# A top-p attention kernel: the turned attention matrix is stored in 256-byte pieces, and three small steps change places

## The chip, the cores and the metric

The kernel runs on one core of a Trainium2 chip. The metric is the device time of one execution in microseconds (us). Before the change three runs took 2835.29, 2838.84 and 2841.28 us; their median, 2838.84, is the time to compare with. The profile shown below is of one further execution.

## The reference

The input is x (4096 rows of 256), and adj (4096 x 4096, mostly zero, held dense). With h = relu(layernorm(x)) the layer computes, in 32-bit floats:

```python
R = (adj + I) / rowsum(adj + I)
Xf = Xa = h;  Z = 0
for n in range(2):
    q, k = Xa @ W1.T @ W2.T, Xa @ W3.T          # 64 columns each
    probs = softmax(q @ k.T)                     # 4096 x 4096
    A = probs kept up to a cumulated 0.9, largest first, rows scaled to sum 1
    Xf, Xa = R @ Xf, A @ Xa
    Z += Xf @ U1[n].T + Xa @ U2[n].T
return x + layernorm(h + Z) * g + b
```

A row keeps its largest probabilities until their sum reaches 0.9. The kernel finds for each row the smallest probability that it keeps, without sorting the row.

## The kernel before, in words

Each step treats 32 tiles of 128 rows; over the two steps these are tiles 0 to 63. A row of logits, 4096 wide, fills one of three buffers E. The steps are software pipelines: a loop over bodies b, each of which holds other stages of the tiles b − 1 to b + 3, written out by hand in the program of each engine. Nothing is planned by a compiler: the order in the code is the order on each engine, and semaphores tie the engines together.

**PE** (`body`, L654 on) does, per body: two chunks of 1024 logits of tile b + 2, the pieces `a[0]` and `a[1]` of the adjacency product, in step 0 the projections of the posts (`project`), the first half of the attention product of tile b − 1 (`attention(n, b - 1, 0)`, L611), two logits chunks of tile b + 3, the second half of the attention, and the pieces `a[2]` and `a[3]`, between which in step 0 stand the transposes `turn_posts` (L631). In the middle of a step each of the four is two pieces; a piece is 256 KB of adj and four matmuls of 128 x 128 weights (each of which the profile counts twice).

**ACT** (`body`, L731 on) evaluates a row's guess of the threshold three times (first, middle, last), each evaluation being two passes over 4096 elements: `relu_sum` (L713) and `sign_sum` (L720). It also computes the exponentials, copies posts out of PSUM, and in step 0, last in its body, copies the finished attention sum out of `psA` (L786) with its scale `al`. That copy signals `mixed_ready`, for which `turn_posts` and the next tile's attention wait. `turn_posts` puts its results into PSUM, from which ACT copies them to `xT` (L746) behind `sign_sum` of the last evaluation of the next body.

**DVE** (`body`, L1102 on) takes the logits out of PSUM, lists the probabilities below the threshold in M (`list_below`, L891), selects the eight largest of each segment, finds the smallest kept one, and zeroes what is not kept in E (`keep`, L975, a half at a time). A flag over all rows tells whether a row needs a correction: it is gathered by `gather_blocks` and `gather_all` and read into a register by `gathered`, on which DVE branches. In the next body `turn` (L1092) transposes E into M in blocks of 32 x 32, a half at a time.

**SP** issues every DMA, in one order. A DVE transpose turns within 32 partitions only, so M goes through HBM (`t_s`) and comes back as AT with the partitions in the right order: `store_turned` (L349) writes a half, `load_turned` (L359) reads it in four DMAs of 32 partitions each. In `body` (L362 on) stand ahead of them the adjacency pieces that have a free slot in a ring of six, for which SP waits until PE has used the old ones (`adj_used`, L318); then come the two stores, the loads of both halves, more adjacency pieces, the next q, and in step 0 the stores of z, k, q and v.

**POOL** computes the next thresholds from ACT's sums.

In M as it is before, element r of a block of 32 goes to column `h*2048 + a*512 + r*16 + j`: a step of 16 elements, 64 bytes, for the transpose's writes. PE reads the weights of its attention matmuls out of AT with the same step (`lhs`, L596). A store of a half moves whole rows of 8 KB, a load moves pieces of 2 KB.

Of the kernel before, what the change touches and what calls it, by code (L numbers as in the profile page):

```python
# [14 lines left out]
P = 128  # L15
# [29 lines left out]
def adj_preln_kernel(nc, x_d, adj_d, w1_d, w2t_d, w3t_d, u1t_d, u2t_d, g_d, b_d, out_d):  # L45
# [20 lines left out]
    with ExitStack() as ctx:  # L66
# [10 lines left out]
        k_s = scratch("k_s", (NT, P, P))  # L77
        v_s = scratch("v_s", (NT, P, D))
        z_s = scratch("z_s", (NT, P, D))
        t_s = scratch("t_s", (2, 2, 4, P // 4, 4, 512))  # L80

        XA = sb("XA", [P, NT, W])
        XB = sb("XB", [P, NT, D])
# [107 lines left out]
        powers_ready = [sem(f"powers_ready{i}") for i in range(3)]  # L191
        step_ready = [sem(f"step_ready{i}") for i in range(2)]
        thr_ready = sem("thr_ready")
        turned = sem("turned")
        al_ready = sem("al_ready")
        attn_read = sem("attn_read")
# [98 lines left out]
        def _(sp):  # L295
# [47 lines left out]
            def store_turned(G, h):  # L343

                sp.wait_ge(turned, 2 * G + h + 1)
                if G >= 2:

                    sp.wait_ge(at_in[h][G % 2], 64 * (G // 2))
                sp.dma_start(t_s[G % 2, h].rearrange("b c a x -> (b c) (a x)"),  # L349
                             M[:, h * HALF:(h + 1) * HALF]).then_inc(m_stored[h], 16)  # L350

            def load_turned(G, h):

                sp.wait_ge(m_stored[h], 16 * (G + 1))
                if G > 0:

                    sp.wait_ge(attn_read, 2 * (G - 1) + h + 1)
                for a in range(4):
                    sp.dma_start(AT[32 * a:32 * a + 32, h * HALF:(h + 1) * HALF].rearrange("c (b x) -> c b x", b=4),  # L359
                                 t_s[G % 2, h, :, :, a, :].rearrange("b c x -> c b x")).then_inc(at_in[h][G % 2], 16)  # L360

            def body(n, b):  # L362
                G = n * NT + b
# [163 lines left out]
        def _(pe):  # L527
# [65 lines left out]
                                                X_adj[:, jt, :], start=False, stop=(jt == NT - 1))  # L593
                    last.then_inc(adj_used, 1)

            lhs = AT[:, :].rearrange("p (h m j) -> p h j m", h=2, j=CH)  # L596

            def attention(n, t, h):

                G = n * NT + t  # L600
                pe.wait_ge(at_in[h][G % 2], 64 * (G // 2 + 1))
                if h == 0:
                    if n == 0 and t > 0:
                        pe.wait_ge(mixed_ready, t)
                    elif n == 1 and t == 0:
                        pe.wait_ge(v_in, 16)
                    elif n == 1:
                        pe.wait_ge(h_done, t)
                for j in range(CH):
                    jt = h * CH + j  # L610
                    last = nc.tensor.matmul(psA[:, 0:D], lhs[:, h, j], XA[:, jt, 0:D],  # L611
                                            start=(jt == 0), stop=(jt == NT - 1))
                last.then_inc(attn_read, 1)

# [39 lines left out]
            def body(n, b):  # L654
                j = first_piece[n, b]
                a = places(n, b)
                if tile(b + 2):
                    logits(n, b + 2, 2)
                    logits(n, b + 2, 3)
                adjacency(j, a[0])  # L660
                adjacency(j + a[0], a[1])
                if n == 0 and has_event(b - 1):
                    project(b - 1)
                if tile(b - 1):
                    attention(n, b - 1, 0)
                if tile(b + 3):
                    if n == 0 and b == -3:
                        pe.wait_ge(first_lo, NG)
                    if n == 1 and b == -3:
                        pe.wait_ge(k_in, 32)  # L670
                    pe.wait_ge(q_in[(b + 3) % 2], 16 * (n * NT // 2 + (b + 3) // 2 + 1))
                    logits(n, b + 3, 0)
                    logits(n, b + 3, 1)
                if tile(b - 1):
                    attention(n, b - 1, 1)
                adjacency(j + a[0] + a[1], a[2])
                if n == 0 and has_event(b):
                    turn_posts(b)
                adjacency(j + a[0] + a[1] + a[2], a[3])

            for n in range(STEPS):
                for b in range(FIRST_BODY, LAST_BODY + 1):
# [3 lines left out]
        def _(act):  # L686
# [44 lines left out]
            def body(n, b):  # L731
                G = n * NT + b

                if tile(b):
                    relu_sum(n, b, LAST)
                if tile(b + 1):
                    powers(n, b + 1, FIRST)
                if tile(b):
# [39 lines left out]
                if r is not None and r < NT:  # L778

                    act.wait_ge(scales_ready, r + 1)  # L780
                    nc.scalar.activation(y1_t[:], psR[:, 0:D], ACT.Copy, scale=rs[:, r:r + 1]).then_inc(adj_taken, 1)
                if n == 0 and tile(b - 1):

                    act.wait_ge(attn_read, 2 * G)
                    act.wait_ge(al_ready, G)
                    nc.scalar.activation(xa_t[:], psA[:, 0:D], ACT.Copy, scale=al[(G - 1) % 4]).then_inc(mixed_ready, 1)  # L786

            for n in range(STEPS):
                for b in range(FIRST_BODY, LAST_BODY + 1):
                    body(n, b)  # L790
# [2 lines left out]
        def _(v):  # L793
# [155 lines left out]

            def gather_all():  # L950

                V.tensor_reduce(anyi[0:1, 0:1], anyf[0:1, :], AX, ALU.max)

            def gathered():

# [129 lines left out]
                    v.nop()  # L1085
                v.nop()

            turned_to = M[:, :].rearrange("p (h a r j) -> p h j a r", h=2, a=4, j=CH)

            def turn(G, h):  # L1090

                V.transpose(turned_to[:, h], E[G % 3][:, h * HALF:(h + 1) * HALF].rearrange(  # L1092
                    "p (j a r) -> p j a r", j=CH, a=4)).then_inc(turned, 1)

            def take_logits(n, t, c):

# [5 lines left out]
            def body(n, b):  # L1102
# [47 lines left out]
                if tile(b):  # L1150
                    if G > 0:

                        v.wait_ge(m_stored[0], 16 * G)
                    else:
                        v.wait_ge(q_stored, 32 * NG)
                    v.wait_ge(thr_ready, G + 1)
                    list_below(G, 0)
                    fence()
                    segments(0, SEGS // 2)
# [21 lines left out]
                                    ALU.subtract).then_inc(kq_ready, 1)  # L1181
                if tile(b):
                    if G > 0:
                        v.wait_ge(m_stored[1], 16 * G)
                    list_below(G, 1)
                    fence()
                    above(G)
                    segments(SEGS // 2, SEGS)
                    fence()
                    rounds()  # L1190
                    smallest_kept(p)
                    V.scalar_tensor_tensor(ekeep, bad, 0.0, estar, ALU.is_equal, ALU.mult)
                    V.scalar_tensor_tensor(flag_a[:, 0:1], bad, OPEN, tie, ALU.mult, ALU.add)
                    fence()
                    V.transpose(flag_b[:], flag_a[:])
                    keep(G, ekeep, 0)
                    fence()
                    gather_blocks()
                    fence()
                    gather_all()  # L1200
                    fence()
                    flag = gathered()
                    keep(G, ekeep, 1)
                    with v.If(flag > 0):
                        fence()
                        with v.If(flag > int(OPEN) - 1):
                            slow(G)
                        with v.Else():
                            drop_last(G)
                        v.nop()  # L1210
                    with v.Else():
                        v.nop()
                    v.nop()
# [32 lines left out]
```

## Time and profile before

| | |
|---|---|
| median of three runs | 2838.84 us (2835.29 to 2841.28) |
| the profiled execution | 2839.54 us, span 2837.8 us |
| busy share of the span: PE, PE weight loads, DVE, ACT, POOL | 85%, 74%, 82%, 65%, 36% |
| mean granted TensorE clock | 0.925 of full speed |
| DMA engines: mean rate, bytes | 161 GB/s, 458 MB |
| stores of M: DMAs, size, median from issue to landing | 128, 1024 KB, 5.2 us |
| loads of AT | 512, 256 KB, 6.9 us |
| the chain that ended last, by engine | issue 42%, PE 19%, POOL's sequencer 11%, DMA 10%, DVE 10% |

A page of the profile shows one execution. In the rows, a line names its instruction by the kernel's line, the engine, the operation and out<-in; PE is the matmuls, PEld the weight loads, SPq the DMA issues. The number in square brackets at the end of a line of a timeline is the time for which the engine stood idle ahead of it, and what ended that. Shares of busy time are means over stages with different limits, so the waits of single tiles have to be read beside them.

### The profile page before, as it was taken

The page shows a single profiled execution, that of the slowest core. Times are in us where ns is not written, and L with a number is a line of the kernel's source. Part 1 is how long each engine was busy: PE and PEld are TensorE (multiplying, and loading weights), DVE is VectorE, ACT ScalarE, POOL GpSimd, SP SyncE. Part 2 cuts the span into 40 slices and gives each one's busy share as a digit, 9 for nine tenths or more (in the row PEclk, how much of TensorE's full clock was granted, in tenths as well). Part 3 has the DMA queues.
Part 4 walks back from the last instruction along what each step waited for, and adds up shares of the span by engine and source line. Part 5 has one row for each costly group of instructions (what it writes and reads, how often), then busy time and mean ns, then how long its engine had stood idle before and what let it go on. Part 6 is the DMA issues. An engine that isn't in the chain of part 4 may idle for free.

```text
span 2837.8 us, 37241 instructions
## 1 busy us (share of the span) xinstructions
PE 2403.3 (85%) x10308; PEld 2102.4 (74%) x10308; DVE 2313.1 (82%) x5462; ACT 1843.6 (65%) x1331; POOL 1008.8 (36%) x2952
## 2 busy tenths in 40 slices
PE   5679999999999999999786888878688888988644
PEld 3568888888888888887675777777578777877544
DVE  5388888888888888888528888898888888888884
ACT  3777787777776777775168666766467766676540
POOL 0232222222222232222014544545355544555352
PEclk9799999999999999999897999989799999999877
DMA  4245665566655665556653665565455565556434
GB/s 153 74 138 161 184 192 161 165 172 189 177 172 154 182 195 170 166 162 181 197 177 101 186 189 157 153 178 167 120 159 156 174 193 170 165 157 183 122 91 113
DMA packets 227822, 458.02 MB, mean 161 GB/s; under 512 B 24224, under 2 KB 79072, under 8 KB 211104
## 3 DMA queue, kind: packets, MB, share of 16 engines
q1 hardware_dynamic: 227488, 454.62, 55.0%
q14 instruction: 253, 2.07, 0.2%
q8 instruction: 81, 1.33, 0.2%
HBM read 297.24 MB, written 157.29 MB: 160 GB/s over the span
## 4 chain that ended last, share of the span: by engine, by line
issue 42%; PE 19%; POOLq 11%; DMA 10%; DVE 10%; DVEq 5%; POOL 3%; SPq 1%
PE psA L611 12%; POOLq L444 11%; DMA AT<-t_s 5%; PE psR L592 5%; DVEq L798 4%; DMA t_s<-M 4%; DVE cand L898 2%; DVE M L891 2%; DVE M L1092 1%; SPq L359 1%; DVE E L1099 1%; POOL thr L478 1%; POOL frac L454 1%; POOL frac L459 1%; POOL walk L452 1%
## 5 line engine op out<-in xcount | busy, mean ns | idle before, releaser
L611 PE MATMUL psA<-XA,AT 128*128 128x256 f32 x4096 | 1019.5, 411 | 274.4 <-DMA AT<-t_s 274.4
L611 PEld LDWEIGHTS psA<-XA,AT 128*128 128x128 f32 x4096 | 960.2, 306 | 338.7 <-DMA AT<-t_s 299.9
L713 ACT ACTIVATE sink<-E,thr 128x4096 uint8<-128x4096 f32 x192 | 712.3, 3710 | 183.4 <-DVE thr L876 110.2
L720 ACT ACTIVATE sink<-E,thr 128x4096 uint8<-128x4096 f32 x192 | 712.2, 3710 | 15.0 <-issue 0.4
L1092 DVE STREAM_TRANSPOSE M<-E 128x2048 f32<-128x2048 f32 x128 | 475.5, 3715 | 43.3 <-issue 42.8
L592 PE MATMUL psR<-XA,adj 128*128 128x257 f32 x2048 | 464.3, 381 | 0.0
L592 PE MATMUL psR<-XB,adj 128*128 128x256 f32 x2048 | 459.6, 383 | 2.3 <-DMA adj<-adj_dram 2.3
L592 PEld LDWEIGHTS psR<-XB,adj 128*128 128x128 f32 x2048 | 394.3, 193 | 59.1 <-DMA adj<-adj_dram 2.7
L592 PEld LDWEIGHTS psR<-XA,adj 128*128 128x128 f32 x2048 | 388.3, 191 | 57.9
L757 ACT ACTIVATE E<-E,negmax 128x4096 f32<-128x4096 f32 x64 | 236.9, 3702 | 274.1 <-DVE negmax L1143 274.1
L465 POOL TENSOR_TENSOR walk<-power 128x2 f32<-128x2 f32 x192 | 84.2, 438 | 849.2 <-ACT power L728 849.2
L891 DVE SCALAR_TENSOR_TENSOR M<-E,thr 128x2048 f32<-128x2048 f32 x130 | 305.1, 2347 | 81.4 <-POOL thr L482 55.2
L1099 DVE TENSOR_SCALAR_CACHE_REDUCE E<-psL 128x1024 f32<-128x1024 f32 x256 | 308.8, 1219 | 70.3 <-PE psL L572 57.4
L898 DVE MAX8 cand<-M 128x8 f32<-128x256 f32 x1040 | 352.0, 411 | 4.7
L975 DVE SCALAR_TENSOR_TENSOR E<-E,small 128x2048 f32<-128x2048 f32 x130 | 302.9, 2331 | 47.4 <-issue 47.4
L571 PE MATMUL psL<-K,qt 128*128 128x512 f32 x512 | 232.7, 454 | 73.4 <-DVE E L1099 65.5
L451 POOL TENSOR_TENSOR frac<-ssum,slope 128x2 f32<-128x2 f32 x192 | 93.6, 487 | 551.4 <-ACT sink L720 551.3
L786 ACT ACTIVATE xa_t<-psA,al 128x256 f32<-128x256 f32 x32 | 15.2, 474 | 313.4 <-PE psA L611 313.4
L572 PE MATMUL psL<-K,qt 128*128 128x512 f32 x512 | 208.3, 407 | 0.0
L571 PEld LDWEIGHTS psL<-K,qt 128*128 128x128 f32 x512 | 100.5, 196 | 110.6 <-DVE E L1099 82.9
L572 PEld LDWEIGHTS psL<-K,qt 128*128 128x128 f32 x512 | 100.7, 197 | 19.5
L908 DVE MAX8 order<-cand 128x8 f32<-128x128 f32 x325 | 95.1, 293 | 20.2 <-issue 1.4
(159 smaller groups left out, 2175.0 us busy)
## 6 DMA issues: line engine op xcount, KB each, us to landing
adj<-adj_dram SPq DMA_DIRECT2D x512, 256.0 KB, 3.3
t_s<-M SPq DMA_DIRECT2D x128, 1024.0 KB, 5.2
AT<-t_s SPq DMA_DIRECT2D x512, 256.0 KB, 6.9
qt<-q_s SPq DMA_DIRECT2D x64, 128.0 KB, 9.4
XB<-x_dram SPq DMA_DIRECT2D x4, 1024.0 KB, 9.6
z_s<-z_t SPq DMA_DIRECT2D x32, 128.0 KB, 7.9
q_s<-kq_t SPq DMA_DIRECT2D x32, 128.0 KB, 7.5
v_s<-v_t SPq DMA_DIRECT2D x32, 128.0 KB, 7.4
```

The costliest lines, as they stand in the source:

```text
L444: pool.drain()
L571: nc.tensor.matmul(o, qt[:, t % 2, 0, :], K2[:, lo:lo + 512], start=True, stop=False)
L572: last = nc.tensor.matmul(o, qt[:, t % 2, 1, :], K2[:, lo:lo + 512], start=False, stop=True)
L592: last = nc.tensor.matmul(psR[:, 0:w], adj[:, j % RING, k * P:(k + 1) * P], X_adj[:, jt, :], start=False, stop=(jt == NT - 1))
L611: last = nc.tensor.matmul(psA[:, 0:D], lhs[:, h, j], XA[:, jt, 0:D], start=(jt == 0), stop=(jt == NT - 1))
L713: nc.scalar.activation(sink[:], E[G % 3][:], ACT.Relu, bias=thr[p], scale=-1.0, accum_out=rsum[p])
L720: nc.scalar.activation(sink[:], E[G % 3][:], ACT.Sign, bias=thr[p], scale=-1.0, accum_out=ssum[p]).then_inc(sums_ready[role], 1)
L891: V.scalar_tensor_tensor(M[:, c], e[:, c], thr[p], e[:, c], ALU.is_le, ALU.mult, accum_out=below2 if half else below)
L898: V.max(cand[:, 8 * s:8 * s + 8], M[:, s * w:(s + 1) * w])
L975: V.scalar_tensor_tensor(e[:, c], e[:, c], least, e[:, c], ALU.is_ge, ALU.mult, accum_out=kept[half][G % 4])
L1092: V.transpose(turned_to[:, h], E[G % 3][:, h * HALF:(h + 1) * HALF].rearrange("p (j a r) -> p j a r", j=CH, a=4)).then_inc(turned, 1)
L1099: V.tensor_scalar(E[G % 3][:, c * LC:(c + 1) * LC], psL[:, c % 2, :], -1.0, None, ALU.mult, ALU.min, accum_out=cmin[G % 4][:, c:c + 1]).th ...
```

## The change

The layout of M, of AT and of `t_s` between them is changed so that element r of a block lands in M with a step of two elements (8 bytes); PE reads the weights with that step too. A half of M now leaves in four DMAs of 32 partitions, in pieces of 256 bytes, and each partition of a load is one run of 8 KB. The counts that the semaphore `m_stored` reaches grow from 16 to 64 a tile.

On DVE the flag is gathered ahead of both keeps and signals `flag_ready`; the register is read behind the second keep. On ACT the copy of the attention's sum leaves the end of body b − 1 and stands in body b behind `relu_sum(n, b, LAST)`. On PE `turn_posts` stands behind both of the last two groups of adjacency pieces.

```diff
-        t_s = scratch("t_s", (2, 2, 4, P // 4, 4, 512))
+        t_s = scratch("t_s", (2, 2, P // 4, 4, CH // 2, 4, 64))
...
-                sp.dma_start(t_s[G % 2, h].rearrange("b c a x -> (b c) (a x)"),
-                             M[:, h * HALF:(h + 1) * HALF]).then_inc(m_stored[h], 16)
+                for b in range(4):
+                    sp.dma_start(t_s[G % 2, h, :, :, :, b, :].rearrange("c a j x -> c (a j) x"),
+                                 M[32 * b:32 * b + 32, h * HALF:(h + 1) * HALF].rearrange("c (j x) -> c j x", x=64)
+                                 ).then_inc(m_stored[h], 16)
...
-                sp.wait_ge(m_stored[h], 16 * (G + 1))
+                sp.wait_ge(m_stored[h], 64 * (G + 1))
...
                 for a in range(4):
-                    sp.dma_start(AT[32 * a:32 * a + 32, h * HALF:(h + 1) * HALF].rearrange("c (b x) -> c b x", b=4),
-                                 t_s[G % 2, h, :, :, a, :].rearrange("b c x -> c b x")).then_inc(at_in[h][G % 2], 16)
+                    sp.dma_start(AT[32 * a:32 * a + 32, h * HALF:(h + 1) * HALF],
+                                 t_s[G % 2, h, :, a].rearrange("c j b x -> c (j b x)")).then_inc(at_in[h][G % 2], 16)
...
-            lhs = AT[:, :].rearrange("p (h m j) -> p h j m", h=2, j=CH)
+            lhs = AT[:, :].rearrange("p (h i m j) -> p h i j m", h=2, i=CH // 2, j=2)
...
-                    last = nc.tensor.matmul(psA[:, 0:D], lhs[:, h, j], XA[:, jt, 0:D],
+                    last = nc.tensor.matmul(psA[:, 0:D], lhs[:, h, j // 2, j % 2], XA[:, jt, 0:D],
...
-                adjacency(j + a[0] + a[1], a[2])
+                adjacency(j + a[0] + a[1], a[2] + a[3])
                 if n == 0 and has_event(b):
                     turn_posts(b)
-                adjacency(j + a[0] + a[1] + a[2], a[3])
...
                 if tile(b):
                     relu_sum(n, b, LAST)
+                if n == 0 and tile(b - 2):
+
+                    act.wait_ge(attn_read, 2 * (G - 1))
+                    act.wait_ge(al_ready, G - 1)
+                    nc.scalar.activation(xa_t[:], psA[:, 0:D], ACT.Copy, scale=al[(G - 2) % 4]).then_inc(mixed_ready, 1)
...
-                if n == 0 and tile(b - 1):
-
-                    act.wait_ge(attn_read, 2 * G)
-                    act.wait_ge(al_ready, G)
-                    nc.scalar.activation(xa_t[:], psA[:, 0:D], ACT.Copy, scale=al[(G - 1) % 4]).then_inc(mixed_ready, 1)
-
...
-            turned_to = M[:, :].rearrange("p (h a r j) -> p h j a r", h=2, a=4, j=CH)
+            turned_to = M[:, :].rearrange("p (h a i r j) -> p h i j a r", h=2, a=4, i=CH // 2, j=2)
...
                 V.transpose(turned_to[:, h], E[G % 3][:, h * HALF:(h + 1) * HALF].rearrange(
-                    "p (j a r) -> p j a r", j=CH, a=4)).then_inc(turned, 1)
+                    "p (i j a r) -> p i j a r", i=CH // 2, j=2, a=4)).then_inc(turned, 1)
...
-                        v.wait_ge(m_stored[1], 16 * G)
+                        v.wait_ge(m_stored[1], 64 * G)
...
                     V.transpose(flag_b[:], flag_a[:])
+                    fence()
+                    gather_blocks()
+                    fence()
+                    gather_all().then_inc(flag_ready, 1)
                     keep(G, ekeep, 0)
-                    fence()
-                    gather_blocks()
-                    fence()
-                    gather_all()
-                    fence()
+                    keep(G, ekeep, 1)
+                    v.wait_ge(flag_ready, G + 1)
                     flag = gathered()
-                    keep(G, ekeep, 1)
                     with v.If(flag > 0):
```

## Rows read from the trace of the kernel before

**Rows 1.** The page's first line.
```profile
span 2837.8 us, 37241 instructions
```

**Rows 2.** The waits: engine, line waited for: us in total, times, longest us.
```profile
PE psA L611 <- DMA AT<-t_s: 274.4, 64, 29.1
...
SPq L349 <- DVE M L1092: 288.8, 63, 23.9
```

**Rows 3.** Timeline of PE, one tile of step 1: start us, us, engine, line.
```profile
1674.42 7.07 PE L592 MATMUL psR<-XB,adj 128*128 128x256 f32 x32
...
1683.17 7.07 PE L592 MATMUL psR<-XB,adj 128*128 128x256 f32 x32
1695.72 10.02 PE L611 MATMUL psA<-XA,AT 128*128 128x256 f32 x32 [5.48 <-DMA AT<-t_s]
...
1714.92 7.07 PE L592 MATMUL psR<-XB,adj 128*128 128x256 f32 x32
```

**Rows 4.** Timeline of SP's queue, the same tile.
```profile
1681.94 0.85 SPq L349 DMA_DIRECT2D t_s<-M  x2
1687.21 4.34 SPq L359 DMA_DIRECT2D AT<-t_s  x8
```

**Rows 5.** Timeline of DVE, the same tile: the two turns.
```profile
1671.49 3.72 DVE L1092 STREAM_TRANSPOSE M<-E 128x2048 f32<-128x2048 f32 x1 [0.63 <-issue]
...
1678.22 3.68 DVE L1092 STREAM_TRANSPOSE M<-E 128x2048 f32<-128x2048 f32 x1
```

**Rows 6.** Timeline of PE, one tile of step 0.
```profile
599.62 2.34 PE L592 MATMUL psR<-XA,adj 128*128 128x257 f32 x10
...
616.75 7.42 PE L611 MATMUL psA<-XA,AT 128*128 128x256 f32 x32 [1.50 <-DMA AT<-t_s]
...
625.86 7.22 PE L611 MATMUL psA<-XA,AT 128*128 128x256 f32 x32
...
636.83 0.38 PE L631 MATMUL psP<-ident,xa_t 128*128 128x128 f32 x2
...
637.48 3.65 PE L592 MATMUL psR<-XA,adj 128*128 128x257 f32 x16
```

**Rows 7.** Timeline of PE: attention starts of tiles 1 and 28, of 28.
```profile
218.77 1.04 PE L611 MATMUL psA<-XA,AT 128*128 128x256 f32 x3 [0.62 <-DMA AT<-t_s]
...
1292.17 1.03 PE L611 MATMUL psA<-XA,AT 128*128 128x256 f32 x3 [1.31 <-DMA AT<-t_s]
```

**Rows 8.** Stretches; the last three columns: granted clock, DMA share, GB/s.
```profile
1684.50:1687.50 3.00, 3.00 (x16) 2.64 (x15) 1.24 (x8) 2.14 (x1) 0.00 (x0) 1.00 1.01 426
1691.50:1695.50 4.00, 0.00 (x0) 0.00 (x0) 3.84 (x10) 2.06 (x1) 3.26 (x7) 0.87 1.03 222
1700.30:1701.00 0.70, 0.70 (x3) 0.53 (x2) 0.59 (x3) 0.70 (x2) 0.56 (x2) 0.50 1.06 407
1.50:3.00 1.50, 0.00 (x0) 0.00 (x0) 0.00 (x0) 0.50 (x1) 0.03 (x1) 1.00 0.36 82
1864.90:1873.90 9.00, 9.00 (x33) 8.32 (x34) 8.19 (x26) 8.85 (x5) 7.01 (x16) 0.81 0.83 224
```

**Rows 9.** Groups of DVE: count | busy us, mean ns | idle before.
```profile
L1092 DVE STREAM_TRANSPOSE M<-E 128x2048 f32<-128x2048 f32 x128 | 475.5, 3715 | 43.3 <-issue 42.8
...
L891 DVE SCALAR_TENSOR_TENSOR M<-E,thr 128x2048 f32<-128x2048 f32 x130 | 305.1, 2347 | 81.4 <-POOL thr L482 55.2
L975 DVE SCALAR_TENSOR_TENSOR E<-E,small 128x2048 f32<-128x2048 f32 x130 | 302.9, 2331 | 47.4 <-issue 47.4
```

**Rows 10.** Timeline of ACT, step 0, around the copy of the attention's sum.
```profile
633.12 0.47 ACT L786 ACTIVATE xa_t<-psA,al 128x256 f32<-128x256 f32 x1 [8.78 <-PE psA L611]
633.67 3.71 ACT L713 ACTIVATE sink<-E,thr 128x4096 uint8<-128x4096 f32 x1
...
641.45 0.78 ACT L746 COPY xT<-psP 128x768 f32<-128x768 f32 x1
```

**Rows 11.** Timeline of PE: an attention half behind a longer idle stretch.
```profile
1864.86 9.06 PE L611 MATMUL psA<-XA,AT 128*128 128x256 f32 x32 [3.64 <-DMA AT<-t_s]
```

More of the change, by code:

```diff
@@ L193, in adj_preln_kernel @@
         thr_ready = sem("thr_ready")
+        flag_ready = sem("flag_ready")
         turned = sem("turned")
@@ L950, in gather_all @@
             def gather_all():
-                V.tensor_reduce(anyi[0:1, 0:1], anyf[0:1, :], AX, ALU.max)
+                return V.tensor_reduce(anyi[0:1, 0:1], anyf[0:1, :], AX, ALU.max)
             def gathered():
@@ L1151, in body @@
                     if G > 0:
-                        v.wait_ge(m_stored[0], 16 * G)
+                        v.wait_ge(m_stored[0], 64 * G)
                     else:
@@ L1195, in body @@
                     V.transpose(flag_b[:], flag_a[:])
-                    keep(G, ekeep, 0)
                     fence()
@@ L1199, in body @@
                     fence()
-                    gather_all()
-                    fence()
+                    gather_all().then_inc(flag_ready, 1)
+                    keep(G, ekeep, 0)
+                    keep(G, ekeep, 1)
+                    v.wait_ge(flag_ready, G + 1)
                     flag = gathered()
-                    keep(G, ekeep, 1)
                     with v.If(flag > 0):
```

## The prediction

> **What bounds the kernel now.** I read the waits first, then one tile of each step engine by engine, then what the DMA engines moved in single stretches. The profiled execution took 2839.54 us, 2837.8 of it span [rows 1]; the median of the runs shown is 2838.84, so sums made on the profiled execution stand 0.7 us above it. A busy DVE (82%) and a busy PE (85%) suggest one of the two as the bound. The waits say otherwise: PE waited for the turned attention (`AT<-t_s`) in all 64 tiles, 274.4 us in total [rows 2].
>
> One tile of step 1 shows the order. PE ends its adjacency pieces at 1674.42 + 7.07 = 1681.49, then does two logits chunks and four more pieces, until 1683.17 + 7.07 = 1690.24, and stands idle 5.48 us until the first half's attention starts at 1695.72 [rows 3]. SP issues the first store of that tile at 1681.94, 0.45 us behind the end of the adjacency, because the adjacency prefetch ahead of it in SP's order waits for those pieces. The loads start at 1687.21, when that store has landed [rows 4]. DVE's two turns were over at 1671.49 + 3.72 = 1675.21 and 1678.22 + 3.68 = 1681.90 [rows 5]: the first lay finished for over 6 us. So the loop is: adjacency ends, 14.23 us over HBM, attention starts, 26.27 us of PE work to the next end of the adjacency (1714.92 + 7.07 = 1721.99). Sum 40.50.
>
> Step 0 has the same loop with more PE work inside the road: 599.62 + 2.34 = 601.96 to 616.75 is 14.79, of it only 1.50 idle, and 637.48 + 3.65 = 641.13 is 24.38 later [rows 6]. The 28 starts from tile 1 to tile 28 lie (1292.17 − 218.77) / 27 = 39.76 apart [rows 7].
>
> Call L the road from the end of the adjacency to the first half's start. What the change does to L decides; what it does to DVE counts only where DVE was late itself: SP waited for a turn 63 times, 288.8 us [rows 2], mostly for second turns in step 0, where the first store was already out. In SP's timeline I count about ten tiles whose first store waited for its turn, at the edges of the steps and behind the long evaluations.
>
> **The stores.** A half of M is 128 x 2048 x 4 bytes = 1.05 MB. It leaves as one DMA of whole 8 KB rows: with the engines full (share 1.01) 426 GB/s [rows 8], 2.46 us. The store landed 1687.21 − 1681.94 = 5.27 after its issue [rows 4], so 2.81 is not data. The second follows behind it and lands by this at 7.73; the first half of AT is there at 13.78 after the issue, 6.05 later.
>
> The change makes it four DMAs of 32 partitions, in 256-byte pieces, 4096 a half. The trace has no such store; two rows are near. Pieces of 256 bytes (the weights' load at the start) moved 82 GB/s at a share of 0.36, 228 at a full one; transfers over 32 partitions, the AT loads, moved 222 GB/s with the engines full, while adjacency pieces of the same 2 KB, over 128 partitions, made 407 [rows 8]. So a half costs at least 1.05 / 228 = 4.6 us. If both handicaps multiply it is 228 x 222/407 = 124 GB/s, 8.4 us. I take 5.0, near the 222 row, since an engine can spend a small piece's fixed part while its neighbour holds the port; both ends stay in the range. Line rate, 2.46, would need pieces that cost nothing, against the 82 GB/s row.
>
> The Trainium skill (SBUF — State Buffer, Door 1: The DMA port swizzle) says that partitions 0 to 31 reach 8 of 16 ports, some 218 GB/s; the AT loads' 222 agrees. By it the new stores could not beat 4.8 us a half even in large pieces.
>
> **The loads.** They stay on 32 partitions, only in 8 KB rows: 1.05 / 222 = 4.72 as now (2.58 at 407, if the piece and not the span was the limit; a rival below). They are issued when the first store has landed, at 2.81 + 5.0 = 7.8, and then queue behind the second store, which lands at 12.8. With descriptors waiting there is no start-up left, so I add 4.72 and not today's 6.05 (6.05 is kept for the range): 17.5, and L = 0.45 + 17.5 = 18.0. SP issues six DMAs more a tile, at 4.34 / 8 = 0.54 each [rows 4] 3.3 us; they lie inside the 10 us of store data. Behind them in SP's order stand the loads, four adjacency pieces, the q load and the stores of z, k, q, v; the pieces are used only from 1714.92 on, 19 us after the attention starts [rows 3], so their 4 us delay is covered. DVE's mask into M waits for the same stores, 2.5 us later than now, with 6 us of slack ahead of the next adjacency's end.
>
> **The turn and the flag.** The turn takes 3.72 us; another DVE pass over 2048 elements takes 2.35 [rows 9], which I take for the 8-byte step (bounds 2.2 and 3.72): 1.37 x 2 = 2.7 a tile. The idle time ahead of the keep is 47.4 us and ahead of the turn 43.3 over 64 tiles [rows 9]: up to 1.4 a tile, 1.0 taken, zero as the other end. Both end earlier only on DVE, which waits for the loop in some 54 tiles. In the ten others they give 3.7 and the stores take back about 1: −2.7 x 10 = −27 (between −35 and +30).
>
> **Weights read with the new step.** The attention's halves take 7.42 and 7.22 against 7.07 for 32 adjacency matmuls [rows 3, 6]; at most 0.5 a tile, 0.2 taken.
>
> **ACT's copy and PE's order.** The copy waited 8.78 us for PE, and the pass that now goes ahead of it (3.71) fits in that hole. Its gain meets a wait: the copy into xT, at 641.45 now [rows 10], needs PE's transposes, which move behind the last two pieces: 641.1. It starts 0.3 us earlier; that is all, and nothing where PE sets the time. On PE the transposes (636.83 to 637.48, 0.65 us [rows 6]) move from ahead of the adjacency's end into the road; cover in step 0 grows to 14.79 − 1.50 + 0.65 = 13.94.
>
> **The clock.** After an idle stretch of 3.64 us an attention half took 9.06 instead of 7.42 [rows 6, 11], at a mean granted clock of 0.81, between 1.2 and 2.4 GHz, where 1.00 stood before [rows 8]: +1.64. The new idle time in step 0 is 18.0 − 13.94 = 4.1, so each tile pays it. In step 1 each pays it already.
>
> **The sum.** Step 0: 18.0 + 24.38 − 0.65 − 0.2 + 1.64 = 43.2, against 39.76: +3.4 x 28 = +95. Step 1: 18.0 − 14.23 − 0.2 = +3.55 x 26 = +92. Edges −27. Together +160: 2839.5 + 160 = 3000 us.
>
> **Rivals.**
> *Small stores are dearer.* 8.4 a half and 6.05 behind it make L = 0.45 + 2.81 + 16.8 + 6.05 = 26.1: step 0 +11.5 x 28, step 1 +11.7 x 26, edges 0: +626, 3465; with 7 a half and 4.72, L = 22.0, +7.4 x 28 + 7.55 x 26 = +403, 3240. For it: no store of 256 bytes in the trace. Against: reads of that size lost only their fixed part.
>
> The Trainium skill (DMA: Bandwidth & Descriptors, Specifications) says that below 512 bytes the DMA engine reads, changes and writes back. No run here shows it; an estimate that doubles the 4.6 would give 9.2 a half, some 3480 us. It raises this rival's chance.
>
> *Faster: the loads are freed.* If 222 GB/s came from the 2 KB pieces, 8 KB rows load at 407, 2.58, and the stores, not held by the span, take 4.6: L = 0.45 + 2.81 + 9.2 + 2.58 = 15.0. Step 0: 15.0 + 23.53 − 39.76 = −1.2 x 28; step 1: +0.6 x 26; edges −35: −53, 2787. It decides at L of about 15.9: below that the change gains. Against it: adjacency pieces of 2 KB made 407.
>
> *Faster: DVE was the bound after all.* Then 3.7 a tile come back, capped in step 0 by PE's 38: −1.8 x 28 − 3.7 x 26 = −146, 2693. Against it: the first turn lies finished before SP may store it.
>
> **How the numbers follow.** Forecast (stores 4.6 to 6.0 a half, L 17.2 to 20.0: 2950 to 3115) 66%; dearer stores 20%; loads freed 8%; DVE the bound 2%; the remaining 4% lie near no change. The range cuts the dear end and the fast end to about a tenth each: 2870 to 3270. Under 0.2% (some 6 us) this kernel's runs can't tell from no change: faster 0.10, same 0.03, slower 0.87.
>
> **What would show it.** DVE's turns at about 2.35 us and DVE idle more; SP 7.8 us between the first store's issue and the first load; PE idle 4 us ahead of the attention in step 0 and 9 in step 1; attention starts 43 to 44 us apart; a lower mean clock in step 0. Loads above 300 GB/s, or stores of a half under 3 us, would prove it wrong; so would attention starts under 39 us apart.

## The result, and the profile after

The changed kernel took 2940.52 us, the median of four runs (2939.09 to 2941.26), beside 2837.89 for four runs of the kernel before: a ratio of 1.036, 95% interval 1.0342 to 1.0378, or +102.6 us. The forecast had been +160. The sign of the loss and its place on the road were as forecast; the size was not, by a third.

The rows below are of one execution of the kernel after, of 2939.09 us. First the page's opening lines: span, then busy time of each engine. They answer to [rows 1].

```profile
span 2937.3 us, 37561 instructions
...
PE 2404.6 (82%) x10308; PEld 2028.3 (69%) x10308; DVE 2141.2 (73%) x5462; ACT 1847.0 (63%) x1331; POOL 1067.6 (36%) x2952
```

DVE's share fell from 82% to 73%, and the kernel got slower. The waits tell why (engine, line waited for: total, times, longest); they answer to [rows 2].

```profile
PE psA L614 <- DMA AT<-t_s: 392.0, 64, 26.4
...
DVE M L892 <- DMA t_s<-M: 84.5, 26, 5.2
```

The same for SP's queue:

```profile
SPq L351 <- DVE M L1093: 116.0, 17, 18.7
...
SPq L362 <- DMA t_s<-M: 19.0, 47, 1.1
```

PE's wait for the turned attention grew from 274.4 to 392.0 us: +117.6, more than the whole loss. SP waited for a turn only 17 times instead of 63. DVE now waits 84.5 us (25.8 before) for stores to land before it may write M again.

One tile of step 1, on PE (start, duration, line; in brackets the idle time ahead), against [rows 3]:

```profile
1743.49 7.07 PE L595 MATMUL psR<-XB,adj 128*128 128x256 f32 x32
...
1752.24 7.07 PE L595 MATMUL psR<-XB,adj 128*128 128x256 f32 x32
1767.37 10.23 PE L614 MATMUL psA<-XA,AT 128*128 128x256 f32 x32 [8.06 <-DMA AT<-t_s]
...
1786.66 7.07 PE L595 MATMUL psR<-XB,adj 128*128 128x256 f32 x32
```

The adjacency ends at 1750.56 and the attention starts at 1767.37: the road L is 16.81 us, where it was 14.23. PE stands idle 8.06 instead of 5.48. The next end of the adjacency is 1793.73, 43.17 after the last.

SP's queue in the same tile, against [rows 4]:

```profile
1751.02 7.92 SPq L351 DMA_DIRECT2D t_s<-M  x8
1759.05 4.70 SPq L362 DMA_DIRECT2D AT<-t_s  x8
```

Eight store issues hold SP until 1758.94, and the loads follow at once. DVE's two turns in that tile, against [rows 5]:

```profile
1739.20 2.32 DVE L1093 STREAM_TRANSPOSE M<-E 128x2048 f32<-128x2048 f32 x1
...
1746.48 2.31 DVE L1093 STREAM_TRANSPOSE M<-E 128x2048 f32<-128x2048 f32 x1
```

The second is over at 1748.79, 2.2 us ahead of the *first* store's issue: a shorter turn has nothing left to give here.

A tile of step 0, on PE, against [rows 6] (664.20 is the adjacency's last four pieces, behind which now stand the transposes):

```profile
646.27 8.88 PE L614 MATMUL psA<-XA,AT 128*128 128x256 f32 x32 [2.29 <-DMA AT<-t_s]
...
656.84 7.09 PE L614 MATMUL psA<-XA,AT 128*128 128x256 f32 x32
664.20 7.12 PE L595 MATMUL psR<-XA,adj 128*128 128x257 f32 x32
671.15 0.38 PE L634 MATMUL psP<-ident,xa_t 128*128 128x128 f32 x2
```

The first half behind the idle stretch takes 8.88 where it took 7.42; the second stays at full pace.

The attention starts of tiles 1 and 28, against [rows 7]: (1354.59 − 225.49) / 27 = 41.82 us apart, where they were 39.76.

```profile
225.49 1.22 PE L614 MATMUL psA<-XA,AT 128*128 128x256 f32 x2 [4.96 <-DMA AT<-t_s]
...
1354.59 1.57 PE L614 MATMUL psA<-XA,AT 128*128 128x256 f32 x6 [2.83 <-DMA AT<-t_s]
```

Three stretches of the step-1 tile: the stores, the loads, the attention's first half. The last three columns are the granted clock, the DMA share and GB/s, as in [rows 8].

```profile
1754.00:1760.00 6.00, 5.31 (x25) 4.34 (x23) 2.68 (x8) 3.99 (x3) 1.49 (x1) 1.00 0.95 232
1764.00:1767.30 3.30, 0.00 (x0) 0.00 (x0) 3.23 (x7) 3.23 (x1) 2.80 (x4) 0.50 1.06 236
1767.40:1777.60 10.20, 10.20 (x33) 8.50 (x34) 8.89 (x38) 9.97 (x8) 6.92 (x15) 0.70 0.75 217
```

The stores fell from 426 to 232 GB/s; the loads, now in 8 KB rows, make 236 instead of 222. The clock stood at 0.50 (1.2 GHz) at the end of the idle stretch and at a mean of 0.70 in the half behind it.

Groups (count | busy, mean ns | idle ahead), against [rows 9]; and ACT around the copy in step 0, against [rows 10]:

```profile
L1093 DVE STREAM_TRANSPOSE M<-E 128x2048 f32<-128x2048 f32 x128 | 295.7, 2310 | 7.3 <-issue 2.1
L976 DVE SCALAR_TENSOR_TENSOR E<-E,small 128x2048 f32<-128x2048 f32 x130 | 299.3, 2334 | 1.3 <-issue 1.3
```

```profile
663.97 0.47 ACT L742 ACTIVATE xa_t<-psA,al 128x256 f32<-128x256 f32 x1 [7.02 <-PE psA L614]
...
672.01 0.80 ACT L753 COPY xT<-psP 128x768 f32<-128x768 f32 x1 [3.50 <-PE psP L634]
```

The turn takes 2.31 instead of 3.72, and both idle times are nearly gone. ACT's copy still waits for PE in its new place, 7.02 us here instead of 8.78, and behind it ACT waits another 3.50 us for PE's transposes. Over the whole run (waits as in [rows 2]; the copy waited 313.4 us before):

```profile
ACT xa_t L742 <- PE psA L614: 279.4, 32, 23.2
...
ACT xT L753 <- PE psP L634: 114.3, 33, 7.1
```

By stretches of the run, from the two timelines of attention starts: step 0 (tiles 1 to 28) +55.7 us, step 1 (tiles 33 to 58) +45.0, all the rest −1.2, together the +99.5 of the spans. The forecast had +95, +92 and −27.

### The profile page after: what moved, and what is told of

The parts are those of the page before. It is cut to its first block, busy times and chain, and to the rows that moved or that the text cites. A ratio compares the mean times of both kernels' runs of the same rounds, so it can differ in the third digit from the quotient of the medians.

```text
span 2937.3 us, 37561 instructions
## 1 busy us (share of the span) xinstructions
PE 2404.6 (82%) x10308; PEld 2028.3 (69%) x10308; DVE 2141.2 (73%) x5462; ACT 1847.0 (63%) x1331; POOL 1067.6 (36%) x2952
## 4 chain that ended last, share of the span: by engine, by line
issue 41%; PE 23%; POOLq 11%; SPq 9%; DMA 6%; DVE 6%; POOL 3%; DVEq 2%
PE psA L614 15%; POOLq L447 11%; SPq L351 7%; PE psR L595 6%; DMA AT<-t_s 5%; SPq L362 2%; DVEq L799 2%; DVE cand L899 1%; DVE M L892 1%; PE psL L574 1%; PE psL L575 1%; DVE E L976 1%; POOL thr L481 1%; POOL frac L457 1%; POOL frac L462 1%
## 5 line engine op out<-in xcount | busy, mean ns | idle before, releaser
L614 PE MATMUL psA<-XA,AT 128*128 128x256 f32 x4096 | 1037.0, 417 | 392.0 <-DMA AT<-t_s 392.0
L614 PEld LDWEIGHTS psA<-XA,AT 128*128 128x128 f32 x4096 | 881.4, 217 | 541.0 <-DMA AT<-t_s 417.5
L468 POOL TENSOR_TENSOR walk<-power 128x2 f32<-128x2 f32 x192 | 72.6, 378 | 899.5 <-ACT power L730 899.5
L1093 DVE STREAM_TRANSPOSE M<-E 128x2048 f32<-128x2048 f32 x128 | 295.7, 2310 | 7.3 <-issue 2.1
L574 PE MATMUL psL<-K,qt 128*128 128x512 f32 x512 | 227.0, 443 | 52.3 <-DVE E L1100 44.6
L575 PE MATMUL psL<-K,qt 128*128 128x512 f32 x512 | 206.1, 402 | 0.0
L742 ACT ACTIVATE xa_t<-psA,al 128x256 f32<-128x256 f32 x32 | 15.2, 474 | 279.4 <-PE psA L614 279.4
L574 PEld LDWEIGHTS psL<-K,qt 128*128 128x128 f32 x512 | 98.8, 193 | 78.3 <-DVE E L1100 50.0
L474 POOL TENSOR_SCALAR walk<-walk,spread 128x1 f32<-128x1 f32 x192 | 109.6, 571 | 35.1 <-issue 35.1
L470 POOL TENSOR_SCALAR spread<-walk 128x1 f32<-128x1 f32 x192 | 101.1, 526 | 33.8 <-issue 33.8
```

The costliest lines, as they stand in the source:

```text
L574: nc.tensor.matmul(o, qt[:, t % 2, 0, :], K2[:, lo:lo + 512], start=True, stop=False)
L614: last = nc.tensor.matmul(psA[:, 0:D], lhs[:, h, j // 2, j % 2], XA[:, jt, 0:D], start=(jt == 0), stop=(jt == NT - 1))
```

## The experiments

Theory A is the prediction's: the layout lengthens the road, and the small steps (flag, copy, order on PE) matter little. Theory B puts the loss into the small steps. Within A it was open what makes the stores slow, their pieces of 256 bytes or their span of 32 partitions. Ratios are to the kernel before, run beside each; medians of a road or gap are over the middle tiles of a step.

**The small steps alone.** The kernel before, with the flag gathered ahead of both keeps, ACT's copy moved, and PE's transposes behind all four pieces:

```diff
-                adjacency(j + a[0] + a[1], a[2])
+                adjacency(j + a[0] + a[1], a[2] + a[3])
...
+                if n == 0 and tile(b - 2):
...
+                    gather_all().then_inc(flag_ready, 1)
+                    keep(G, ekeep, 0)
```

> The kernel before with the three small steps alone: the flag gathered ahead of both keeps, ACT's copy behind the next last evaluation's first pass, PE's turn_posts behind both groups of adjacency pieces. Layout, stores and loads stay as before. Theory A (the road over HBM from the end of the adjacency to the attention sets the time): the road keeps its length, 14.2 us in step 1 and 15 in step 0; in step 0 the transposes of 0.65 us move into the idle 1.4, so 0.65 x 28 = 18 us go, and some 10 where DVE is late itself: 2812 us (2795 to 2830). Theory B (the small steps carry part of the loss, as ACT's copy comes later): slower than before, over 2845.

Measured: 2807.14 us, ratio 0.9885 (0.9865 to 0.9905). They gain 32 us; B falls.

**The layout alone.** The kernel before with the 8-byte step, four stores a half and loads of 8 KB rows, all else as it was:

```diff
-                sp.dma_start(t_s[G % 2, h].rearrange("b c a x -> (b c) (a x)"),
-                             M[:, h * HALF:(h + 1) * HALF]).then_inc(m_stored[h], 16)
+                for b in range(4):
+                    sp.dma_start(t_s[G % 2, h, :, :, :, b, :].rearrange("c a j x -> c (a j) x"),
...
```

> The change's layout alone: step of 8 bytes, stores in 256-byte pieces over 4 x 32 partitions, loads of 8 KB rows; flag, ACT's copy and PE's order as before. Theory A: the whole loss and a little more, since the 0.65 us of transposes go back ahead of the end of the adjacency in 28 tiles: 2958 us (2940 to 2975), the first half's store landing 6.8 us behind its issue, the second's 4.3 later. Theory B: below 2920, the rest of the loss being the small steps'.

Measured: 2980.69, ratio 1.0496 (1.0468 to 1.0523), 6 us over the stated range. The layout costs 141 us, with a road of 17.05 us in step 0 and 16.94 in step 1. So the small steps give back 40 here, not the 18 or so that the expectation left them. In step 0 PE's idle stretch is 3.9 us and the half behind it takes 9.57, beside 3.0 and 8.87 with the small steps (medians): the shorter idle stretch went with a shorter half.

**Span or pieces?** Two kernels cut the stores of the kernel before into four DMAs each. The first cuts by partitions, 32 each, in whole rows of 8 KB:

```diff
+                for b in range(4):
+                    sp.dma_start(t_s[G % 2, h, b].rearrange("c a x -> c (a x)"),
+                                 M[32 * b:32 * b + 32, h * HALF:(h + 1) * HALF]).then_inc(m_stored[h], 16)
```

> The kernel before with each store of a half cut into four DMAs of 32 partitions, in whole rows of 8 KB: the change's span without its small pieces. If the 32 partitions make the new stores slow (as the AT loads' 222 GB/s), halves land 4.5 to 4.9 us apart, the road grows by 2.5 to 3 us and the time to 2960 to 3010. If the 256-byte pieces make them slow, a half still takes about 2.5 us, the road grows by no more than 0.5 us for the extra issues, and the time is 2835 to 2860.

The second cuts by columns: 128 partitions each, in pieces of 2 KB.

```diff
+                for a in range(4):
+                    lo = h * HALF + a * 512
+                    sp.dma_start(t_s[G % 2, h, :, :, a, :].rearrange("b c x -> (b c) x"),
+                                 M[:, lo:lo + 512]).then_inc(m_stored[h], 16)
```

> The kernel before with each store of a half cut into four DMAs by columns: 128 partitions each, 2 KB a partition. As many DMAs as in the split by partitions, and smaller pieces, but the whole span. If the span of 32 partitions is what makes the split stores slow, a half takes about 2.7 us (2 KB pieces over 128 partitions moved 407 GB/s) and the time is 2840 to 2870. If the number of DMAs is, halves land 4 us apart and the time is 2960 to 3000, as with the split by partitions.

Measured: by partitions 2990.41, ratio 1.0518 (1.0494 to 1.0543); by columns 2851.66, ratio 1.0049 (1.0032 to 1.0066). A stretch of the stores, and SP's row of them, by partitions:

```profile
1785.00:1790.50 5.50, 5.50 (x27) 4.85 (x26) 2.85 (x12) 3.76 (x3) 0.00 (x0) 1.00 0.96 283
```

```profile
1783.32 7.12 SPq L350 DMA_DIRECT2D t_s<-M  x8
```

and by columns:

```profile
1647.00:1650.00 3.00, 3.00 (x16) 2.64 (x15) 1.98 (x11) 1.11 (x1) 0.00 (x0) 1.00 1.03 384
```

```profile
1645.47 4.85 SPq L351 DMA_DIRECT2D t_s<-M  x8
```

With eight DMAs in both, 32 partitions make 283 GB/s and 128 make 384. By partitions the kernel loses 151 us, of which the number of DMAs can be at most the 15 of the cut by columns: the span costs some 136. The 256-byte pieces take the 283 to the 232 of the kernel after.

The landings show the parts on the road itself. In step 1 the second half's store lands 7.7 us after the first one's issue in the kernel before, 8.1 cut by columns, 10.1 cut by partitions and 11.3 with the layout alone (medians). So four DMAs add 0.5, the span 2.0 and the small pieces 1.2. Behind that store the first half of AT follows after 5.9 us by partitions and after 5.1 with the layout alone, whose loads have rows of 8 KB; so the pieces lengthen the road by only 0.35, from 16.59 to 16.94.

**A DVE that is slower.** The kernel after with each turn done twice:

```diff
+                for twice in range(2):
...
+                last.then_inc(turned, 1)
```

> The changed kernel with each turn done twice, so that DVE has about 4.8 us more in every tile; nothing else. Theory A (DVE's gain counts only in the ten tiles whose stores wait for the turn): the first turns end 7 to 9 us ahead of the adjacency's end and the added time fits in; 2975 us (2940 to 3000). Rival (DVE's time counts in every tile): 64 x 4.8 = 307 us more, 3240.

Measured: 2985.54, ratio 1.0522 (1.0495 to 1.0548), 45 us over the kernel after (medians). PE and DVE in one tile of step 1:

```profile
1763.42 7.07 PE L595 MATMUL psR<-XB,adj 128*128 128x256 f32 x32
```

```profile
1757.50 4.70 DVE L1096 STREAM_TRANSPOSE M<-E 128x2048 f32<-128x2048 f32 x2
...
1766.41 4.69 DVE L1096 STREAM_TRANSPOSE M<-E 128x2048 f32<-128x2048 f32 x2
```

The adjacency ends at 1770.49. The first turn lay finished since 1762.20, and the second ends at 1771.10, in time for its store behind the first. Of the 47.7 us between the two profiled spans, 6 fell in step 0, 13 in step 1 and 29 at the edges of the steps. 4.8 us in every tile would be 307: in the middle of a step DVE is not the bound.

**Stores of whole rows, pieces in the loads.** The kernel after with one store DMA of 128 partitions a half, and the 256-byte pieces read by sixteen load DMAs a half:

```diff
+                sp.dma_start(t_s[G % 2, h].rearrange("b c a j x -> (b c) (a j x)"),
+                             M[:, h * HALF:(h + 1) * HALF]).then_inc(m_stored[h], 16)
...
+                    for b in range(4):
+                        sp.dma_start(to[:, :, b, :], t_s[G % 2, h, b, :, a]).then_inc(at_in[h][G % 2], 16)
```

> The changed kernel, but each half of M is stored as before, in one DMA of 128 partitions and whole 8 KB rows, and the 256-byte pieces move into the loads: 16 DMAs of 32 partitions a half. Theory A (the road sets the time, and its growth is the stores' split over 32 partitions): halves land 2.5 us apart again, the first 5.2 us behind its issue; SP's 16 issues a half, 0.45 us each, hold the first half until 15 us behind the first store's issue; the road is 15.5 us instead of 16.8; 2805 us (2780 to 2850). Rival (256-byte pieces are dear wherever they stand): loads of a half take over 6 us, the road is over 17 us and the time over 2940.

Measured: 2829.89, ratio 0.9976 (0.9958 to 0.9993). SP:

```profile
1674.27 0.85 SPq L350 DMA_DIRECT2D t_s<-M  x2
1679.41 15.66 SPq L362 DMA_DIRECT2D AT<-t_s  x32
```

The loads start 5.14 us after the first store, as before the change, and the road is 15.59 in step 0 and 15.19 in step 1. With the same turn and the same small steps as the kernel after, and the same small pieces, only now in the loads, this is 111 us less: the loss sits in the stores' form.

**All stores ahead of the adjacency prefetch.** If the road begins because the stores stand behind the prefetch's waits, they can go first. The kernel after with the prefetch line moved behind both stores:

```diff
-                pieces(first_piece[n, b] + RING)
...
+                pieces(first_piece[n, b] + RING)
```

> The changed kernel with one step of SP's order moved: both stores of a tile stand ahead of the adjacency prefetch that waits for the last pieces of the body before, instead of behind it. Nothing else differs, no work is added or left out. Theory A: the stores go out when the turns end, 6 to 9 us ahead of the adjacency's end, so the idle time ahead of the attention (3.1 us a tile in step 0, 7.8 in step 1) nearly goes, until PE's own work of 37.6 us in step 0 and DVE's 35 in step 1 set the time: 2650 us (2610 to 2710). Rival (the loss sits in the stores' share of the DMA engines or elsewhere, not in the road): above 2850.

Measured: 2998.99, ratio 1.0559 (1.0539 to 1.058). A clear miss: 349 us over the expectation, and slower than what it was to mend. PE's waits and SP's, then SP, DVE's second turn and PE in a tile of step 0:

```profile
PE psR L596 <- DMA adj<-adj_dram: 243.0, 60, 8.7
PE psA L615 <- DMA AT<-t_s: 177.3, 35, 26.1
```

```profile
SPq L351 <- DVE M L1094: 1175.8, 122, 44.7
```

```profile
603.99 8.59 SPq L351 DMA_DIRECT2D t_s<-M  x8
612.62 2.69 SPq L320 DMA_DIRECT2D adj<-adj_dram  x4
615.41 3.91 SPq L362 DMA_DIRECT2D AT<-t_s  x8
```

```profile
606.37 2.31 DVE L1094 STREAM_TRANSPOSE M<-E 128x2048 f32<-128x2048 f32 x1
```

```profile
608.17 3.64 PE L596 MATMUL psR<-XA,adj 128*128 128x257 f32 x16
616.99 5.71 PE L596 MATMUL psR<-XA,adj 128*128 128x257 f32 x16 [5.18 <-DMA adj<-adj_dram]
```

The wait for AT is gone in step 0 (0.04 us in the mean), but the adjacency's pieces are issued only when SP is through with the stores, and PE stands for them instead. Two things hold SP there. The eight issues take 8.59 us, of which 1.4 are a wait for the second turn, over at 608.68. And SP waits 1175.8 us for DVE's turns in all, where it waited 116.0 in the kernel after: the prefetch now stands behind DVE too. I had counted the store issues as short and had not asked what the prefetch would wait for. Against the kernel after step 0 lost 69 us; step 1 gained 23, and the rest lost 12.

**Two pieces later.** A middle way: of the four adjacency pieces that SP issues ahead of the stores two stay there, and two go behind the loads.

```diff
-                pieces(first_piece[n, b] + RING)
+                pieces(first_piece[n, b] + RING - 2)
```

It was put into three kernels: the one after, the one before with the small steps, and the one with stores of whole rows.

> The changed kernel with two of the four adjacency pieces that SP prefetches ahead of the stores issued behind the loads: these two are used only at the end of the next body. The stores then wait for the piece that PE ends 3.5 us before its last. Theory A: the road, counted from the adjacency's end, falls from 16.8 to 13.3 us, the idle time goes in step 0 and falls to 4.5 in step 1, and no adjacency piece comes late: 2725 us (2690 to 2770), faster than the kernel before. Rival (as with all stores first, something else then waits for SP's queue): above 2850.

> The same move of two adjacency pieces, in the kernel before with the three small steps. Theory A: here DVE's turns, 3.7 us each, end only 2.4 us (step 0) ahead of the adjacency's end and the second one behind it, so the stores can't go 3.5 us earlier; DVE's 38 us a tile set the time in both steps: 2765 us (2740 to 2795), and the changed layout with the same move is faster than this. Rival (the layout is worth nothing even then): below the time of the changed layout with the same move.

> The whole-row stores with the 256-byte pieces in 16 loads a half, and two adjacency pieces issued behind the loads, both on top of the changed layout, flag, copy and PE order. Theory A: with the short turn the stores can go 3.5 us earlier and their halves land 2.5 us apart, so the road counted from the adjacency's end falls to about 12.5; step 0 is then bound by PE's work (37.6 us a tile), step 1 keeps some 3 us of idle time: 2705 us (2680 to 2735), faster than either kernel with the two pieces moved (2737.7 and 2735.7). Rival (SP's 32 load issues, 14 us a tile, delay the adjacency pieces behind them, and PE waits for those): over 2740, with waits of PE for adj.

Measured: after, 2737.7, ratio 0.9649 (0.9625 to 0.9673); before with small steps, 2735.73, 0.9652 (0.9629 to 0.9674), 4 us below its range, perhaps because the expectation had left out what the flag's new place frees on DVE in each tile (the gaps ahead of keep and turn in [rows 9], 47.4 + 43.3 us over 64 tiles, are 1.4 + 7.3 there), which no run tries alone; whole rows, 2692.68, 0.9502 (0.9472 to 0.9533), which beats both kernels. That the changed layout would be the faster one with this move did not hold: the first two times can't be told apart, so here the layout is worth nothing in total. The kernel after, so changed, on PE and SP in step 1:

```profile
1612.96 7.07 PE L595 MATMUL psR<-XB,adj 128*128 128x256 f32 x32
...
1633.23 10.15 PE L614 MATMUL psA<-XA,AT 128*128 128x256 f32 x32 [4.46 <-DMA AT<-t_s]
```

```profile
1614.88 2.05 SPq L320 DMA_DIRECT2D adj<-adj_dram  x2
1617.03 8.51 SPq L351 DMA_DIRECT2D t_s<-M  x8
1625.64 4.80 SPq L362 DMA_DIRECT2D AT<-t_s  x8
1630.48 2.79 SPq L320 DMA_DIRECT2D adj<-adj_dram  x6
```

The store is issued at 1617.03, 3.00 us ahead of the adjacency's end at 1620.03 instead of 0.46 behind it; the road itself is as long as ever, and 3.5 us of it disappear under PE's work. With whole rows, PE waits less still:

```profile
1621.99 8.88 PE L613 MATMUL psA<-XA,AT 128*128 128x256 f32 x32 [2.92 <-DMA AT<-t_s]
```

The attention starts lie 37.79 us apart in step 0 and 39.93 in step 1 (after), 38.61 and 39.06 (before with small steps), 37.57 and 38.43 (whole rows). With the road partly under cover step 0 has another bound, as 400 us of it show (busy PE, PEld, DVE, ACT, POOL, then clock, DMA share, GB/s), first after, then before with the small steps:

```profile
500.00:900.00 400.00, 394.58 (x1828) 336.21 (x1827) 337.87 (x836) 315.09 (x247) 133.62 (x411) 1.00 0.69 184
```

```profile
500.00:900.00 400.00, 391.03 (x1794) 348.43 (x1794) 360.79 (x834) 304.71 (x236) 120.36 (x396) 1.00 0.61 177
```

PE is at work for 394.58 of 400 us. Here the layout of the change gains 0.8 us a tile; in step 1, where PE still waits for AT, it loses 0.9. Stores of whole rows behind the same turn keep the gain and turn the loss into a gain of 0.6 (38.43 against 39.06).

## Why the prediction was right in sign and too large

The time lies inside the stated range of 2870 to 3270, but 9 us below the case that was given 66% (2950 to 3115). The two steps were forecast to lose 187 us and lost 101; the edges were to give 27 and gave 1. The second miss hid a part of the first.

**The bound** was read rightly. PE waits for AT in all tiles, more than before, and DVE's time hardly counts in the middle of a step: the turn's 2.31 (forecast 2.35) and the freed gaps bought nothing there, and doubling the turn cost 19 us over the middle of both steps. "DVE's mask into M waits for the same stores" with 6 us of slack: it does wait, 84.5 us in 26 tiles, but as the doubled turn shows DVE has such time to spare in the middle of a step.

**The store half is the term that was mis-sized.** "I take 5.0" stands in the prediction; 1.05 MB / 232 GB/s is 4.5, and the two halves land 4.3 us apart in the median (in step 0 6.8 and 11.1 after the first issue, forecast 7.8 and 12.8). That is even under the 4.6 that the prediction called the least, and no run shows the reason that it gave for its 5.0, a fixed part spent while a neighbour holds the port. Of the 1.7 us, 1.4 are data of two halves, and 0.3 the start-up. Behind the second store the first half of AT takes 5.2, not 4.72: at 236 GB/s the half is 4.4 of data, so the rate was a little better than forecast, and 0.8 remain beyond the data, where the forecast had nothing. So L is 0.46 + 11.1 + 5.2 = 16.8, where the forecast had 18.0.

**The loads' time of issue came out right for a wrong reason.** Forecast: 7.8 us after the first store, when that has landed. Measured: 8.1 in the median, but SP's wait for landed stores, in the kernel before

```profile
SPq L359 <- DMA t_s<-M: 185.9, 107, 4.9
```

shrank to 19.0: the loads wait because eight store issues hold SP for 7.92 us (in the tile shown), 0.99 each, where the prediction had six more issues at 0.54 each "inside the 10 us of store data". It likely did no harm, since the second half's store still filled the engines (share 0.95); in the kernel with the stores first it was a part of the loss.

**Step 0.** Between tiles 1 and 28 the road grew by 1.66 us in the median, from 15.18 to 16.84, and by 1.93 in the mean: the one tile read before, 14.79, was a little short. The clock's term was mis-sized too. The first half of the attention grew from 7.44 to 8.87 in the median, but by only 1.04 in the mean (7.79 to 8.83; forecast +1.64). "Each tile pays it" did not hold: six halves of 27 took 9.0 us already before, and three still took 7.2 after. Spacings add up as means: 1.93 + 1.04, less the transposes' 0.65 and some 0.1 for the second half (7.22 to 7.09), are 2.2 a tile against a measured 2.06; the forecast was 3.4.

That 3.4 had luck in it. The prediction's own terms for the tile before make 14.79 + 24.38 = 39.17, but it took the new sum less the measured mean, 39.76. On like terms the forecast would have been +4.0 a tile, some 16 us further off in all.

**Step 1.** The road grew by 2.59 in the median (14.22 to 16.81) instead of 3.8, and by 2.11 in the mean, since it got shorter in tiles 40 and 44, whose stores had waited for DVE behind a long evaluation (22.9 to 18.1 and 38.3 to 36.4). A term was missing: the first half behind the longer idle stretch (8.0 us, before 5.4) took 9.24 in the median instead of 9.71 (means 9.37 and 9.61). 2.11 − 0.24 − 0.14 = 1.7 against a measured 1.80; the forecast was 3.55. The prediction said that step 1 pays the clock already, which held; that it would pay a little less I can't explain, and in both kernels single halves lie anywhere from 8.6 to 10.3.

**The edges** were to give 27 us and gave 1.2: the start +6.7, the passage between the steps +2.0, the end −9.9. SP still waits there for turns, 17 times, 116.0 us, so DVE counts there, as the doubled turn's 29 us at the edges show; which part of the longer road ate the gain in each is not settled.

**ACT's copy** met the wait that was forecast, 114.3 us over 33 at the copy into `xT`; but it did not lose its own, 279.4 us in its new place after 313.4. What the move is worth was not tried alone. The three small steps together are worth 32 us in the old layout, 26 of them in step 0, where the transposes' 0.65 a tile are some 18, and 40 in the new.

**The rivals.** "Small stores are dearer": 4.3 to 4.5 a half, not 7 or 8.4; the two handicaps did not multiply. "The loads are freed by 8 KB rows": 236 GB/s, it falls. Its turning point, a road of about 15.9, fits in sign the one experiment that lies near it: whole-row stores gave 15.59 and 15.19 and a gain of 0.24%. "DVE the bound": falls; even with two pieces later and the slow turn, PE is busier in step 0 than DVE (391.03 and 360.79 of 400 us).

## What to carry to other kernels

Look first at what ends the longest wait, and follow that road back to its first instruction; a saving on an engine that lies finished before the road begins is worth nothing, and a change of layout that pays for it on the road loses. Where a road can't be shortened, start it earlier: moving two prefetches behind it, one constant, gained more than everything else here, and moving all of them made the kernel slower, because they then stood behind the stores' issues and behind DVE. When a layout needs small pieces on one side of a round trip, try both sides: the same 256 bytes cost 111 us more in the stores, where they brought a span of 32 partitions with them, than in the loads, which had that span anyway.

## What the runs showed of the hardware

Stores over 32 partitions in 8 KB rows moved 283 GB/s, loads over 32 partitions 222 to 236. The Trainium skill (SBUF — State Buffer, Door 1: The DMA port swizzle) gives some 218 GB/s for such a span. The loads agree nearly; the stores of SBUF are faster by 30% (halves 4.0 us apart, where the prediction worked out no less than 4.8 from it), and there the measurement decides. Why is open: where the four DMAs of a half overlap, more than one span may be in transfer, and no run separates this.

The Trainium skill (DMA: Bandwidth & Descriptors, Specifications) says that below 512 bytes the DMA engine does a read-modify-write. The stores in 256-byte pieces lost 18% beside 8 KB rows over the same span (283 to 232 GB/s), which is far from the doubling that the prediction worked out from it.

An SP issue is not a fixed price. Eight stores of the same size held SP 4.85 us when they moved at 384 GB/s, 7.12 at 283 and 7.92 at 232, each with the engines full (shares 0.95 to 1.03): the slower the data, the longer the issues; why, no run shows. The thirty-two loads in 256-byte pieces took 15.66 us with the engines only 65% busy (145 GB/s from 1682 to 1688), so there it was not the data that held SP.

The step of 8 bytes shortened a transpose of 128 x 2048 from 3.715 to 2.310 us, and the attention's weight loads, read with the same step, from a mean of 306 to 217 ns; behind the matmuls that was worth only the 7.22 to 7.09 of a half.
